# Softmax of a pair of units on VectorE: maximum and difference of one unit, then of the other

### What is the reference?

```python
# two layers, 8 heads of 64, windows of 64 queries that see 128 keys
sim = jnp.einsum('bhwid,bhwjd->bhwij', bq, bk)
sim = jnp.where(mask, -jnp.finfo(sim.dtype).max, sim)
attn = jax.nn.softmax(sim, axis=-1)
out = jnp.einsum('bhwij,bhwjd->bhwid', attn, bv)
...
# causal attention, 16 heads of 8
scores = jnp.einsum('bhqd,bhkd->bhqk', q, k)
scores = jnp.where(causal, scores, -jnp.inf)
attn = jax.nn.softmax(scores / np.sqrt(DK), axis=-1)
ctx = jnp.einsum('bhqk,bhkd->bhqd', attn, v)
```

### What does the change do?

The two maxima stood ahead of the two differences; now each unit's maximum is followed by its own difference. The helper `step` adds the semaphore increment and makes VectorE wait for that instruction's end before the next. The operations, their shapes and the places of the pair in every engine's order stay.

```diff
             def less_maxima_of_pair(hs, n, turned, ht, ns):
 
-                before = steps[1]
-                scores = [Sb[i][:].rearrange("p (s k) -> p s k", s=ns) for i in range(2)]
-                maxima = [MX[:, (n + i) % 4, 0:ns] for i in range(2)]
                 for i in range(2):
+                    scores = Sb[i][:].rearrange("p (s k) -> p s k", s=ns)
+                    maxima = MX[:, (n + i) % 4, 0:ns]
                     dve.wait_ge(s_full.sem(n + i), s_full.did(hs, n + i))
-                    V.tensor_reduce(maxima[i], scores[i], AX, ALU.max).then_inc(dstep, 1)
-                    steps[1] += 1
-                for i in range(2):
-                    dve.wait_ge(dstep, steps[0] + before + i + 1)
+                    step(V.tensor_reduce(maxima, scores, AX, ALU.max))
                     for u in turned[i]:
                         dve.wait_ge(t_full.sem(u), t_full.did(ht, u))
-                    V.tensor_tensor(PR[:, (n + i) % 4, :].rearrange("p (s k) -> p s k", s=ns), scores[i],
-                                    maxima[i].unsqueeze(2).broadcast_to([P, ns, 512 // ns]), ALU.subtract)\
+                    V.tensor_tensor(PR[:, (n + i) % 4, :].rearrange("p (s k) -> p s k", s=ns), scores,
+                                    maxima.unsqueeze(2).broadcast_to([P, ns, 512 // ns]), ALU.subtract)\
                         .then_inc(s_free.sem(n + i), 1)
```

### What does the profiler show before the change?

How to read it: one execution, slowest core, us unless ns; L and a number is a source line. 1 busy time by engine, 2 the same in 40 slices (tenths; PEclk the granted TensorE clock), 3 DMA queues, 4 the chain that set the end, 5 groups by cost and what they waited for, 6 DMA issues and landing times.

```text
span 1036.7 us, 20519 instructions
## 1 busy us (share of the span) xinstructions
PE 757.7 (73%) x6965; PEld 560.9 (54%) x7000; DVE 641.2 (62%) x1544; ACT 493.3 (48%) x897; POOL 386.5 (37%) x464
## 2 busy tenths in 40 slices
PE   3687876697899659888985998798494386656560
PEld 1355563466667536666663676477363265555450
DVE  2676756595777649566855974965572052554555
ACT  1453644457566445557553744654253064433410
POOL 5443616341531444132415610810317400544461
PEclk9899997699999979989998998999687598998975
DMA  5900000000000000000000000000223121121104
GB/s 148 183 1 1 1 1 0 2 2 1 2 2 2 1 3 2 1 1 2 2 1 1 1 2 1 0 2 2 77 81 105 37 112 43 42 55 42 32 26 132
DMA packets 39913, 29.80 MB, mean 29 GB/s; under 512 B 7570, under 2 KB 37260, under 8 KB 39564
## 3 DMA queue, kind: packets, MB, share of 16 engines
q1 hardware_dynamic: 37260, 23.28, 8.8%
q0 software_dynamic: 2560, 5.28, 1.6%
HBM read 19.03 MB, written 9.52 MB: 28 GB/s over the span
## 4 chain that ended last, share of the span: by engine, by line
PE 41%; DVE 21%; issue 16%; ACT 9%; POOL 6%; DVEq 4%; DMA 1%; another core or an unknown queue 1%; SPq 1%; POOLq 0%; ACTq 0%
PE psM L777 16%; ACT arena L1130 5%; DVE arena L1453 4%; PE psT L816 4%; PE psO L777 4%; PE psS L846 4%; PE psO L861 3%; PE psS L807 3%; DVE PR L1345 2%; DVEq L1649 2%; POOL arena L1801 2%; DVE arena L1444 2%; POOL arena L1804 2%; ACT L1130 2%; DVE arena L1461 1%
## 5 line engine op out<-in xcount | busy, mean ns | idle before, releaser
L777 PE MATMUL psM<-arena 128*128 128x128 f32 (+6 forms) x1136 | 273.3, 387 | 47.8 <-DVE arena L1453 22.4
L1130 ACT ACTIVATE arena<-psT 128x512 f32<-128x512 f32 (+2 forms) x296 | 150.2, 530 | 174.8 <-PE psT L816 40.6
L777 PEld LDWEIGHTS psM<-arena 128*128 128x128 f32 (+4 forms) x1136 | 161.8, 200 | 103.6 <-DVE arena L1453 37.9
L1130 ACT ACTIVATE arena<-psM 128x512 f32<-128x512 f32 (+2 forms) x168 | 88.8, 544 | 151.0 <-PE psM L777 147.5
L1339 DVE TENSOR_REDUCE MX<-psS 128x4 f32<-128x512 f32 (+1 forms) x160 | 102.8, 684 | 68.5 <-PE psS L807 35.4
L1782 POOL TENSOR_SCALAR RS<-MV 128x2 f32<-128x2 f32 x56 | 13.1, 234 | 352.3 <-DVE MV L1486 201.8
L1801 POOL TENSOR_TENSOR arena<-arena,powm 128x8 f32<-128x8 f32 x64 | 108.7, 1698 | 5.3
L1130 ACT ACTIVATE PR<-PR 128x512 f32<-128x512 f32 x160 | 93.3, 625 | 24.5 <-DVE PR L1345 24.3
L816 PE MATMUL psT<-ident,PR 128*128 128x128 f32 x640 | 93.5, 279 | 12.8 <-ACT arena L1130 7.7
L1345 DVE TENSOR_TENSOR PR<-psS,MX 128x512 f32<-128x512 f32 x160 | 102.3, 681 | 0.0
L816 PEld LDWEIGHTS psT<-ident,PR 128*128 128x128 f32 x640 | 72.7, 143 | 38.6 <-issue 29.2
(11 more groups left out here) (188 smaller groups left out, 1182.8 us busy)
## 6 DMA issues: line engine op xcount, KB each, us to landing
arena<-in_L_ffn_w SPq DMA_DIRECT2D x50, 128.0 KB, 2.3
xg_scratch<-zeros SPq DMA_DIRECT2D x12, 260.0 KB, 9.5
arena<-xg_scratch SPq DMA_DIRECT2D x12, 260.0 KB
arena<-yt_scratch SPq DMA_DIRECT2D x4, 512.0 KB, 5.6
arena<-in_L_ffn_wqkv SPq DMA_DIRECT2D x2, 768.0 KB, 4.8
arena<-in_L_ffn_ln_g SPq DMA_DIRECT2D x1, 1024.0 KB, 6.5
arena<-in_L_ffn_ln_b SPq DMA_DIRECT2D x1, 1024.0 KB, 8.7
out<-arena SPq DMA_DIRECT2D x4, 256.0 KB, 2.3
```

Source lines behind the costliest of these rows:

```text
L777: return nc.tensor.matmul(o, lhsT, rhs, start=start, stop=stop)
L1130: return nc.scalar.activation(o, i, f, **kw)
```

### How long did it take before?

| | before |
|---|---|
| profiled execution, time | 1038.63 us |
| its span | 1036.7 us |
| PE busy | 757.7 us (73%) |
| DVE busy | 641.2 us (62%) |
| ACT busy | 493.3 us (48%) |
| POOL busy | 386.5 us (37%) |
| maxima (line 1339) | x160, 102.8 us busy, 684 ns each; idle before them 68.5 us |
| differences (line 1345) | x160, 102.3 us busy, 681 ns each; idle before them 0.0 us |
| share of the chain that ended last | PE 41%, DVE 21%, issue 16%, ACT 9% |
| pairs' first and last instruction | 40.9 us and 851.1 us from the span's start |

### Did it help?

Change in run time: +1.8%.

The changed kernel took 1057.21 us (median of 10 runs, 1054.38 to 1058.04) against 1037.29 us (1033.99 to 1042.43) for the kernel before: a ratio of 1.0183, 95% interval 1.0165 to 1.0202, or about 20 us more. The profiled execution of it has a span of 1056.2 us where the one of before has 1036.7.

The account below looks back on a forecast made before the run. No single engine was taken as full; the chain alternates between TensorE, VectorE and ScalarE. Forty chain pairs at 0.24 us make 9.6 us; half, about +5 us, gave 1041 us, range 1035 to 1048.

Parts of the forecast that it names:

- The main cause: VectorE's pairs: a difference directly behind its maximum must wait for its end, a wait until now hidden under the other maximum.
- The direction: Whole kernel: about 5 us slower; chance 0.42 for slower by over 0.5%, 0.50 within 0.5%, 0.08 faster by over 0.5%.
- The price per pair: VectorE's pairs: each difference starts 0.72 us after its maximum, 0.12 us more twice per pair, from 2.40 to 2.64 us.
- The share that reaches the end: Chain that ended last: 40 of eighty pairs at 0.24 us make 9.6 us, of which half counts, about +5 us.
- the earlier first exponential: ScalarE: the first exponential of a pair can start 0.48 us earlier, as the first difference ends 1.40 instead of 1.88 us in.
- The halving: Chain that ended last: half of the 9.6 us is taken, the rest absorbed by slack and the earlier first exponential.
- The forecast's way to a faster kernel: Where ScalarE or TensorE waits for the first difference, 0.48 us are won; up to 9.6 us, to 1027 us, likelier 1033.

### Why was the prediction wrong?

**The main cause was seen, and it is shown.** VectorE works on pairs of units of 128x512 scores: a maximum and a difference for each. The change puts each maximum directly ahead of the difference that must wait for it. VectorE lets independent neighbours overlap (0.60 us from start to start though each lasts 0.68) and cannot do so across the wait. With the order of before kept and only these waits exposed, two per pair, the kernel took 1056.41 us, a ratio of 1.0171, against 1.0183 for the change itself. With the new order kept and the dependence taken out it took 1040.77 us, 1.0028. With the old order and one exposed wait per pair it took 1046.48 us, 1.0079. The wait alone brings nearly the whole loss, and taking it away removes nearly all of it.

**The direction was right, the size four times too small.** Forecast were 5 us more, in a range from 1035 to 1048 us; measured were 20 us more, 1057.21 us. Two terms of the sum were too small, and a third, the TensorE clock, was not in it.

**The price per pair, a small miss.** The forecast took it from a short dependent neighbour, a reciprocal whose user starts 0.04 us after its end, and added this to 0.68 us: 0.72 instead of 0.60, twice per pair, 0.24 us. That holds for 112 of the 160 differences. The other 48 started 0.79 us or more after their maximum. All of them are among the 80 in the loop of the kernel, which holds 40 of the 80 pairs as two turns of the same code; there an instruction of VectorE's sequencer waits for the maximum and works out the value of a second wait before the difference can start, and with the two waits exchanged none in the loop was later than 0.73 us. The mean pair went from 2.48 to 2.80 us, 0.32 us more, so 80 pairs make 25.6 us of VectorE's sequence and not 19.

**The share that reaches the end: the step that failed.** The forecast let the chain that ended last touch 40 of the 80 pairs, charged 0.24 us for each, and then halved the sum for slack and for the earlier first exponential, which left 5 us. The halving had no row behind it, and the 40 were one stretch of 200 us taken four times, where the whole chain ran through 28. The change lengthened VectorE's sequence by 25.6 us, and the time rose by 20. These readings show why so little was absorbed:

- VectorE's idle time before the maxima fell only from 68.5 to 65.0 us. The scores of a pair come later when the pair before is later, so this idle time is no reserve; it moves along.
- The chain ran through 28 pairs before and 31 after, and spent 62.9 and 82.7 us inside them. 28 pairs at 0.32 us would give only 9.0 us. 23 pairs are on both chains, with 11.0 us more; eight others came in where five left, with 8.9 us more. A chain of one trace shows one path: charging a slowdown only to the pairs on it leaves out the paths that become the longest by the change. That the growth inside the pairs, 19.8 us, is close to that of the span, 19.5, is in part luck: in the old order with two exposed waits it was 19.8 as well, and the span grew by 13.9.
- The waits of TensorE and ScalarE for a difference grew. In the changed kernel (engine, line, what it waited for; us in total, times, longest):

```profile
ACT PR L1130 <- DVE PR L1341: 28.4, 25, 4.8
...
PEld psS L796 <- DVE PR L1341: 15.3, 17, 1.9
PE psS L796 <- DVE PR L1341: 11.6, 8, 2.9
```

Before the change they were 24.3 us in 18 waits, 11.6 in 12 and 9.3 in 8.

**The clock, a term that the forecast left out.** In each of the two turns of the loop the pairs took 7.7 us more of VectorE, but the time lost was 11.0 us in one and 3.4 us in the other. In the first, the granted TensorE clock was 0.97 before and 0.93 after; in the second it was 0.93 in both. In the kernel before, these two turns, with the same work on VectorE, took 182.5 us at 0.97 and 191.0 at 0.93. So some 8 of the 19.5 us between the two profiled executions go with the lower clock of that one turn, by an estimate from these numbers, and in the turn with an unchanged clock less than half of the 7.7 us came through. Over the runs the clock's part is smaller. The median of the mean granted clock fell from 0.900 to 0.892, and the 19 runs of the kernel before reach from 1030.68 us at 0.910 to 1044.38 at 0.889, which gives an estimate of 5 us for that fall. But three runs of the changed kernel at 0.898 to 0.900 took 1054.38, 1057.80 and 1057.83 us, and six of the kernel before at those clocks 1036.30 to 1039.92. So by the runs 15 to 20 us stay at an equal clock, and by the turns of the two profiled executions some 12 us. The two readings aren't brought together here, but either is over twice the 5 us of the forecast: the halved share fails with the clock set aside too.

**The earlier first exponential brought nothing.** The forecast's way to a faster kernel was that the first difference of a pair ends about half a microsecond sooner, up to 9.6 us in all. With the new order and no dependence, where it ends 0.60 us sooner and nothing ends later, the kernel was not faster but 0.28% slower (interval 0.04 to 0.52%). ScalarE takes the two exponentials one behind the other, and its wait for the differences was 23.5 us in 23 waits there against 24.3 in 18 before: hardly less in all.

**What stays open.** The 3 us of that last kernel are not explained by VectorE's pace, since its pairs take 2.48 us as before. Its median clock was 0.897 against 0.900, which may be a part. Whether the exposed waits themselves lower the TensorE clock, or only met it, is not shown. With the old order and two waits the profiled clock was 0.902, above the 0.898 of before, and the span still 1050.6 us, 13.9 us over that of before, so a lower clock over the whole execution is not what makes the main loss.

### What carries over to other kernels?

On VectorE, put an independent instruction between a producer and its consumer: it hides the end of the one and the wait of the other. Here that was worth 0.12 to 0.2 us for each of two waits in 80 pairs, and 20 us of the kernel. Getting a first result out earlier was worth nothing where the engine that takes it handles the whole pair in order. A slowdown that is spread over the whole kernel shouldn't be discounted by the share of the chain in one trace, as other paths can become the longest. And before two profiles are compared stretch by stretch, compare the clock granted in each stretch.

### What did the runs show of the hardware?

Two neighbours of 128x512 on VectorE start 0.60 us apart without a wait, though each is recorded for 0.68 us, and 0.72 us apart with a wait of the second for the first. Exposing the waits in the old order of instructions cost 1.71% of the kernel (1056.41 us against 1037.84). The Trainium skill, page "VectorE: DVE Perf Modes", section "The DRAIN you can't avoid", says of a chain of eight copies that a semaphore behind each cost nothing extra; by that rule the changed kernel would have taken the time of the one before, and the measurement here disagrees: 1057.21 us against 1037.29. The same section reports that a result read by the very next VectorE instruction without a semaphore came out stale, and that a semaphore or one VectorE instruction in between removes this. No run here left the wait out while the dependence stood.

The distance also hangs on how the wait stands in the code. With the wait for the maximum first and that for the transposes second, 48 of 80 differences inside the loop started at 0.79 us or more and none of the 80 outside it; with the two waits exchanged, none of the 80 in the loop started later than 0.73 us and 79 of the 80 outside it at 0.77 or more. In both places the traces show what stands in the gap: an instruction of the sequencer that waits for the maximum, with the difference behind it. Where the difference waits for the maximum itself (192 of the 320 in the two kernels) it started 0.67 to 0.73 us after it, and behind such an instruction (the other 128) 0.75 us or more.

The granted TensorE clock differs between turns of the same loop code in one execution: 0.97 and 0.93 in the kernel before, where the turns took 182.5 and 191.0 us. Between 224.3 and 231.1 us the changed kernel had the lower level, 1.2 GHz; in the 10 us ahead of that TensorE was busy for 8.17 us at 2.4 GHz. In the kernel before, the clock stayed at 2.4 GHz from 197.9 to 368.4 us, with TensorE busy for 143.2 of these 170.5 us.
